# Attention keys tiled at multiples of 128, edges turned as 37x37 products, turns in three groups per head pair

### What is the reference?

```python
h = jnp.concatenate([h, txt], axis=1)          # 37 + 512 = 549 tokens, 4 batches
q = jnp.einsum('ntc,hdc->nhtd', x, w_q)        # 16 heads of 64; k and v likewise
a = jnp.einsum('nhtd,nhsd->nhts', q, k) * scale
a = jnp.where(causal[None, None, :, :], -jnp.inf, a)
a = jax.nn.softmax(a, axis=3)
y = jnp.einsum('nhts,nhsd->nthd', a, v).reshape(n, t, -1)
return y @ w_o
```

### What was edited?

Key tiles now begin at multiples of 128: four of 128 and a last one of 37, while the query tiles stay as they were. Full 128x128 turns go to the part of a block below the diagonal; the 37x37 corners that are left are turned by a matmul with a slice of the identity, five for each head. The turns of a pair run in three groups, keys 0, then keys 1 and 3, then keys 2 with the corners, each copied out by two instructions for group 1 and 2. All three are made ahead of the next pair's scores, and the order of scores and weighings behind them is new. The turned probabilities of a pair get one buffer that holds all key tiles; the low half of the expert weights is written over its source to make room. Score tile 1 is 166 columns wide and no longer padded to 256.

```diff
+KSTART = [128 * j for j in range(NT)]
+KSIZE = [min(128, T - 128 * j) for j in range(NT)]
+EDGE = T - KSTART[-1]
+KSPAN = T + EDGE
+KBACK = KSPAN - 128
+TGROUPS = [(0,), (1, 3), (2,)]
-NTURN = NT
+NTURN = 3
...
-            es_lo = sb("es_lo", [128, 2, 512], F32R)
-            probT = shared[:, 0:2048].rearrange("p (a h n) -> p a h n", a=2, h=2)
-            probT0 = sb("probT0", [T0, 2, T0])
+            def probT(h, j, lo, hi):
+                at = KSPAN * j if h == 0 else T + KBACK * (NT - 1 - j)
+                return shared[0:KSIZE[j], at + lo:at + hi]
...
-                        parts = [(0, HT), (HT, TP)] if wide else [(0, max(n, 256) if i else n)]
+                        parts = [(0, HT), (HT, TP)] if wide else [(0, n)]
...
-                    def turn_p(b, p, j):
+                    def turn_p(b, p, group):
...
-                            pe.wait_ge(turn_done[h], 1 + at_pair * NTURN + j)
-                            for i in reversed(range(max(j, 1), NT)):
...
-                                mm = nc.tensor.transpose(
-                                    turned[h][0:SIZE[j], at:at + 128],
-                                    prob[:, p % 2, h, P_AT[i] + START[j]:P_AT[i] + START[j] + SIZE[j]],
-                                    ident[:, :])
+                            pe.wait_ge(turn_done[h], 1 + at_pair * NTURN + group)
+                            at = 0
+                            for j in TGROUPS[group]:
+                                for i in reversed(range(j + 1, NT)):
...
+                                    mm = nc.tensor.transpose(
+                                        turned[h][:, at + (i - j - 1) * 128:at + (i - j) * 128],
+                                        prob[:, p % 2, h, P_AT[i] + KSTART[j]:P_AT[i] + KSTART[j] + 128],
+                                        ident[:, :])
+                                at += (NT - 1 - j) * 128
+                            if group == NTURN - 1:
+                                pe.wait_ge(norm_done, (at_pair + 1) * len(BY_POOL))
+                                pe.sem_inc(passed_pe, 1)
+                                for k in range(NT):
+                                    j = NT - 1 - k if h else k
+                                    rows = SIZE[j]
+                                    mm = nc.tensor.matmul(
+                                        turned[h][0:EDGE, at + k * EDGE:at + (k + 1) * EDGE],
+                                        prob[0:rows, p % 2, h, P_AT[j] + KSTART[j]:P_AT[j] + KSTART[j] + EDGE],
+                                        ident[0:rows, rows - EDGE:rows], start=True, stop=True)
                             mm.then_inc(turn_ready[h], 1)
-                    def turn_first(b, p):
...
                     def weigh(b, p, j):
...
-                            pe.wait_ge(turn_done[h], 1 + at_pair * NTURN + j + 1)
+                            pe.wait_ge(turn_done[h], 1 + at_pair * NTURN + (NTURN if j else 1))
...
+                        lo = max(KSTART[j], T0)
...
-                            mm = nc.tensor.matmul(y_text[64 * h:64 * h + 64, at:512], v[0:SIZE[j], j, cols],
-                                                  probT[0:SIZE[j], j % 2, h, 0:512 - at],
+                            mm = nc.tensor.matmul(y_text[64 * h:64 * h + 64, lo - T0:512], v[0:KSIZE[j], j, cols],
+                                                  probT(h, j, lo - KSTART[j], T - KSTART[j]),
                                                   start=(j == 0), stop=(j == NT - 1))
...
                             turn_p(b, p, 1)
-                            turn_first(b, p)
                             weigh(b, p, 0)
-                            for j in range(NT):
-                                if more:
-                                    scores(fr, nxt, NT - 1 - j)
-                                if j + 2 < NT:
-                                    turn_p(b, p, j + 2)
-
-                                if j + 3 < NT:
-                                    weigh(b, p, j + 1)
-                                elif j + 2 > NT - 1:
-                                    weigh(b, p, j)
+                            turn_p(b, p, 2)
+                            if more:
+                                scores(fr, nxt, 4)
+                            weigh(b, p, 1)
+                            weigh(b, p, 2)
+                            if more:
+                                scores(fr, nxt, 3)
+                            weigh(b, p, 3)
+                            if more:
+                                scores(fr, nxt, 2)
+                                scores(fr, nxt, 1)
+                            weigh(b, p, 4)
                             weigh_first(b, p)
+                            if more:
+                                scores(fr, nxt, 0)
...
                             take_turned(b, p, 1)
-                            take_first(b, p)
+                            take_turned(b, p, 2)
                             for j in range(NT):
-                                if j + 2 < NT:
-                                    take_turned(b, p, j + 2)
                                 if more:
                                     expo(fr, nxt, NT - 1 - j)
...
-                    def take_turned(b, p, j):
+                    def take_turned(b, p, group):
...
-                        dve.wait_ge(turn_ready[1], at_pair * NTURN + j + 1)
-
-                        dve.wait_ge(pv_done, 1 + at_pair * NT + j - 1)
-                        w = 512 - (START[max(j, 1)] - T0)
-                        nc.vector.tensor_copy(probT[0:SIZE[j], j % 2, 1, 0:w],
-                                              turned[1][0:SIZE[j], 0:w]).then_inc(turn_done[1], 1)
+                        dve.wait_ge(turn_ready[1], at_pair * NTURN + group + 1)
+
+                        dve.wait_ge(pv_done, 1 + at_pair * NT)
+                        at = 0
+                        for j in TGROUPS[group]:
+                            w = (NT - 1 - j) * 128
+                            ins = nc.vector.tensor_copy(probT(1, j, EDGE, EDGE + w), turned[1][:, at:at + w])
+                            at += w
+                        if group == NTURN - 1:
+                            src = turned[1][0:EDGE, at:at + NT * EDGE].rearrange("p (k n) -> p k n", k=NT)
+                            ins = nc.vector.tensor_copy(edges[1][0:EDGE], src)
+                        ins.then_inc(turn_done[1], 1)
...
                             take_turned(b, p, 1)
+                            take_turned(b, p, 2)
...
                             for j in range(NT):
                                 if more:
                                     masked(fr, nxt, NT - 1 - j)
-                                if j + 2 < NT:
-                                    take_turned(b, p, j + 2)
```

More of the change, by code:

```diff
@@ L173, in fusion_block_kernel @@
             x2T = sb("x2T", [128, CC, TP])
-            shared = sb("shared", [128, 3328])
+            shared = sb("shared", [128, NT * KSPAN + 1024])
             es_hi = sb("es_hi", [128, 2, 512], F32R)
-            es_lo = sb("es_lo", [128, 2, 512], F32R)
             whi, wlo = (w[:, :].rearrange("p (m c n) -> p m c n", m=3, c=CC) for w in (weights_a, weights_b))
@@ L183, in fusion_block_kernel @@
             prob = sb("prob", [128, 2, 2, P_LEN])
-            probT = shared[:, 0:2048].rearrange("p (a h n) -> p a h n", a=2, h=2)
-            es_raw = shared[:, 2048:3072].rearrange("p (a n) -> p a n", a=2)
-            probT0 = sb("probT0", [T0, 2, T0])
+            es_raw = shared[:, NT * KSPAN:NT * KSPAN + 1024].rearrange("p (a n) -> p a n", a=2)
+            def probT(h, j, lo, hi):
+                at = KSPAN * j if h == 0 else T + KBACK * (NT - 1 - j)
+                return shared[0:KSIZE[j], at + lo:at + hi]
+            edges = [shared[:, 0:NT * KSPAN].rearrange("p (k n) -> p k n", k=NT)[:, :, 0:EDGE],
+                     shared[:, T:T + NT * KBACK].rearrange("p (k n) -> p k n", k=NT)[:, :, 0:EDGE]]
             yT = sb("yT", [128, NPAIR, TP])
@@ L245, in fusion_block_kernel @@
             wo_hi, wo_lo, yhi_done, ylo_done = (sem(n) for n in ("wo_hi", "wo_lo", "yhi_done", "ylo_done"))
-            first0_ready, first0_done = sem("first0_ready"), sem("first0_done")
+            edge_zero = sem("edge_zero")
             start = Frame(FIRST, 0, 1, 0, values_apart=True)
@@ L341, in store_piece @@
                         sp.wait_ge(es_lo_done, n + 1)
-                        for half, t in enumerate((es_hi, es_lo)):
-                            sp.dma_start(wsplit[half, e, k], t[:, n % 2, :].bitcast(F32)
-                                         ).then_inc(es_out[n % 2], 16)
+                        for half, t in enumerate((es_hi[:, n % 2, :].bitcast(F32), es_raw[:, n % 2, :])):
+                            sp.dma_start(wsplit[half, e, k], t).then_inc(es_out[n % 2], 16)
                     def store_batch(b):
@@ L358, in _ @@
                     for dst in (x2rows, ysum):
```

(73 more changed lines are left out.)

### What does the profiler show before the change?

How to read it: one execution, slowest core, us unless ns; L and a number is a source line. 1 busy time by engine, 2 the same in 40 slices (tenths; PEclk the granted TensorE clock), 3 DMA queues, 4 the chain that set the end, 5 groups by cost and what they waited for, 6 DMA issues and landing times. The chain is left out here.

```text
span 948.6 us, 19393 instructions
## 1 busy us (share of the span) xinstructions
PE 854.0 (90%) x5952; PEld 652.3 (69%) x5952; DVE 540.0 (57%) x1562; ACT 432.6 (46%) x1188; POOL 384.0 (40%) x460
## 2 busy tenths in 40 slices
PE   4999999989999998999999999998079998999992
PEld 3766666777666686666668767747078887888882
DVE  2776666745666664666767566645643443444441
ACT  2357767505767631777671466751003322223220
POOL 1045646303646420556550233421153444455541
PEclk9999999999999997999999999989558999999997
DMA  9503232311233311232421000001782666543334
GB/s 223 158 2 121 81 134 91 101 61 39 98 125 99 113 57 61 68 123 79 134 82 59 21 2 2 1 1 45 259 288 46 178 178 178 146 88 59 55 47 115
DMA packets 57346, 90.52 MB, mean 95 GB/s; under 512 B 5974, under 2 KB 27080, under 8 KB 57192
## 3 DMA queue, kind: packets, MB, share of 16 engines
q1 hardware_dynamic: 49176, 78.16, 25.1%
q0 software_dynamic: 8064, 11.02, 6.9%
HBM read 53.11 MB, written 37.68 MB: 96 GB/s over the span
## 5 line engine op out<-in xcount | busy, mean ns | idle before, releaser
L406 POOL TENSOR_TENSOR prob<-prob,share 128x549 f32<-128x549 f32 (+4 forms) x288 | 188.1, 676 | 296.2 <-DVE share L910 292.0
L716 ACT ACTIVATE prob<-prob,low 128x549 f32<-128x549 f32 (+4 forms) x320 | 169.2, 530 | 29.0 <-DVE low L904 26.2
L904 DVE CUSTOM_DVE_ANT_0 prob<-work,mask 128x552 f32<-128x552 f32 (+4 forms) x320 | 133.1, 459 | 38.9 <-PE work L544 33.9
L564 PE MATMUL turned<-ident,prob 128*128 128x128 f32 (+1 forms) x896 | 138.1, 285 | 4.3 <-DVE shared L928 2.0
L593 PE MATMUL y_text<-shared,v_mem 37*64 37x512 f32 (+4 forms) x640 | 133.2, 494 | 0.0
L564 PEld LDWEIGHTS turned<-ident,prob 128*128 128x128 f32 (+1 forms) x896 | 99.9, 136 | 34.0 <-issue 22.8
L726 ACT ACTIVATE shared<-turned 37x512 f32<-37x512 f32 (+4 forms) x160 | 74.6, 466 | 91.1 <-PE turned L564 90.0
L1210 POOL DMA_INDIRECT ysum<-yb,row x42 | 66.5, 1583 | 109.3 <-DMA ysum<-yb,row 87.5
L544 PEld LDWEIGHTS work<-qk_hi 64*128 64x128 f32 (+1 forms) x384 | 34.1, 171 | 91.4 <-DVE low L904 43.7
L864 DVE TENSOR_TENSOR qk_lo<-work,qk_hi 128x552 fp32r<-128x552 f32 x64 | 46.9, 732 | 85.3 <-ACT qk_hi L697 85.3
L481 PE MATMUL work<-xhi,weights_a 128*128 128x276 f32 x256 | 81.7, 319 | 11.7 <-issue 6.9
(11 more groups left out here) (190 smaller groups left out, 1809.0 us busy)
## 6 DMA issues: line engine op xcount, KB each, us to landing
ring<-wsplit SPq DMA_DIRECT2D x16, 1536.0 KB, 9.3
wsplit<-es_hi SPq DMA_DIRECT2D x48, 256.0 KB, 2.1
wsplit<-es_lo SPq DMA_DIRECT2D x48, 256.0 KB, 2.4
shared<-_L_ffn_kernel_gating_EDF SPq DMA_DIRECT2D x16, 256.0 KB, 2.8
shared<-in_L_ffn_kernel_up_EDF SPq DMA_DIRECT2D x16, 256.0 KB, 2.9
shared<-in_L_ffn_kernel_down_EFD SPq DMA_DIRECT2D x16, 256.0 KB, 2.9
out<-ysum SPq DMA_DIRECT2D x1, 2196.0 KB, 8.9
acc<-in_txt SPq DMA_DIRECT2D x4, 512.0 KB, 8.8
```

Source lines behind the costliest of these rows:

```text
L406: nc.gpsimd.tensor_tensor(rows, rows, share[0:SIZE[i], p % 2, i, h:h + 1].to_broadcast([SIZE[i], SEEN[i]]), ALU.mult).then_inc(norm_done, 1)
L564: mm = nc.tensor.transpose(turned[h][0:SIZE[j], at:at + 128], prob[:, p % 2, h, P_AT[i] + START[j]:P_AT[i] + START[j] + SIZE[j]], ident[:, :])
L716: nc.scalar.activation(rows, rows, ACT.Exp, scale=-1.0, bias=low[0:SIZE[i], p % 2, i, h:h + 1], accum_out=total[0:SIZE[i], p % 2, i, h:h + ...
L904: nc.vector.tensor_tensor_reduce(dst, src, m, 1.0, 3.0e38, ALU.add, ALU.min, low[rows, p % 2, i, h:h + 1]).then_inc(unit_free, 1)
```

### How long did it take before?

| | |
|---|---|
| time, median of 3 (lowest to highest) | 949.75 us (948.79 to 950.5) |
| the profiled execution: its time / its span | 950.31 us / 948.6 us |
| TensorE matmul busy | 854.0 us (90%) |
| TensorE weight load busy | 652.3 us (69%) |
| VectorE busy | 540.0 us (57%) |
| ScalarE busy | 432.6 us (46%) |
| GpSimd busy | 384.0 us (40%) |
| granted TensorE clock, mean | 0.945 |

### What was predicted before the run?

The prediction took the loop of TensorE's run to the widest scores and the softmax behind it as the bound: 14.8 us per pair, 0.2 us more than before, +6 us over 31 pairs, so 956 us, range 930 to 974 us.

### Did it help?

The kernel now needs 9.0% more time.

The changed kernel takes 1035.85 us (median of 4, 1030.12 to 1038.06) against 949.81 us: 1.0898 times the time before, with a 95% interval of 1.0852 to 1.0943. It is slower by 86 us, more than the range of the prediction held.

The account below looks back on a forecast made before the run.

Parts of the forecast that it names:

- the softmax loop takes over: Per head pair: VectorE and ScalarE's mask and exponential chain, not TensorE, sets the pace; 14.8 us, 0.2 us more than before.
- TensorE's saving: Per head pair: fewer full turns (1.07 us) and narrower weighings (0.7 us), less 1.0 us net for edge products; 0.7 to 0.8 us.
- 6.05: Softmax, from the start of the widest mask until the next Q product may reuse its bank: about 6.05 us.
- 7.54: TensorE from Q to the end of the widest scores, read from the kernel before: 7.54 us.
- 1.53: Work moved ahead of the widest scores: four full turns (0.53 us) and the edge products (1.0 us net).
- the 0.3 us of shorter waits: TensorE from Q to the end of the widest scores: some 0.3 us of shorter waits was expected to go out.
- The rival of 924 us: Edge products overlap at half cost, softmax chain tightens without turn copies, about 0.8 us per pair lands; chance of faster 0.33.

### Why the prediction had the direction and missed the size

The main cause: the change puts all turns of a head pair ahead of the next pair's widest scores. TensorE's run from Q to these scores and the softmax of VectorE and ScalarE behind them stand one after the other in a loop, and the change moves work from beside the softmax into that run. With the third turn group put back behind the widest scores, and the weighings placed around the scores to fit, the kernel took 943.25 us instead of 1035.85 us, with all the new products in it. So the order costs 93 us, and what is left of the change wins some 6 us against 949.81 us. Of the two moves it is the turns that count: with the weighings alone at those places the kernel took 1014.64 us (one execution), and putting the third turn group back as well took the pair at the full clock from 16.36 to 14.48 us.

- *Right: the softmax loop takes over, and TensorE's saving is not paid out.* In the changed kernel TensorE waits 2.1 us per pair for VectorE's masks, which wait for the exponentials. With the corner products left out, 1.23 us less of TensorE work in each pair, the kernel took 997.21 us (one execution), a pair became 1.19 us shorter in the mean, and the waits stayed at 66 us. With the weighings alone at other places, a pair at the full clock took 16.36 us, the same as in the changed order with its waits filled by spare turns, so it is not they that hold the softmax up.

- *Wrong in size: the loop.* The prediction added it up as 6.05 + 7.54 + 1.53 - 0.3 = 14.82 us per pair: the softmax up to the next Q product, TensorE from Q to the end of the widest scores, the work moved into that run, less some waits. At the full clock (spare turns in the waits) it measured 16.36 us. The missing 1.54 us have three parts. From the widest mask to the next Q product 6.05 us were given; it was about 6.36 us (299.93 to 306.29 us in the changed kernel). Between the end of the widest scores and the start of the mask nothing was given; it was 0.27 us (299.66 to 299.93 us). From Q to the end of the widest scores 8.77 us were given and 9.72 us measured: the third turn group costs 1.93 us, or 1.73 us when the 0.2 us of the two small turns that go are taken off, where 1.53 us was counted; the 0.3 us of shorter waits that were subtracted did not come; and the first turn group took 1.24 us instead of 0.8 us at the full clock. The loop of the prediction left GpSimd out: the turns paused until its products of the same pair came to their end (up to 299.57 us, for turns that began at 298.75 us). Over 31 pairs 1.54 us is 48 us.

- *Missed: the clock.* The prediction counted all TensorE work at the clock of the kernel before, and had no term for a fall. Behind waits of 0.86 and 1.20 us, with 0.9 us of work between them, the granted clock fell to 0.50, in 27 of 28 pairs and for some 3 us in most: the eight turns of the first group then took 1.56 us. With the waits filled by spare turns the clock stayed at 1.00 in all of them and the kernel took 1003.56 us: 32 us. The Trainium skill, page "TensorE: Matmul & The Clock Gate", section "What's actually happening", says that the clock follows how busy the engine has been lately. The trace agrees: 0.50 behind the two waits, 1.00 with the waits filled.

- *The sum.* The forecast of 956 us, with 48 us for the loop and 32 us for the clock, comes to 1036 us. That it meets the measured time within 1 us is partly luck, since the loop is priced by one pair: at the ends of a batch pairs went from 17.1 to 18.8 us at the full clock, and in the last batch from 14.1 to 15.6 us.

- *Right in part: what TensorE would save.* The prediction put it at 0.7 to 0.8 us per pair. With the third turn group put back and the weighings placed to fit, where the clock holds, TensorE was busy for 829.4 us against 854.0 us before, 0.77 us over each of 32 pairs; but only some 6 us of it came off the time. The rival of 924 us, in which the saving lands, needed the loop to become shorter when the turn copies leave it. They had only filled time in which VectorE waits for ScalarE (0.53 us before, 1.00 us now, ahead of the first reciprocal), so taking them out shortened nothing.

What stays open: why the loop is still 14.48 us long with the third turn group put back, hardly below the 14.60 us of before. And the third group was not moved with the weighings left in the order of the change.

### What carries over to other kernels?

Where TensorE hands work to a chain on other engines and waits for its result, draw the loop before counting busy time: work ahead of the hand-over counts, work behind it is free until the chain is done. Here 1.23 us taken out ahead of it won 1.19 us per pair in the mean, while 24.6 us less TensorE work, with turns and scores interleaved again, won some 6 us in all. And price a new wait of TensorE twice: by its length, and by the clock behind it, which was more than a third of this loss.

### What did the runs show of the hardware?

Two waits of 0.86 and 1.20 us in a pair of 17 us, one soon after the other, were enough to bring the clock from the 2.4 to the 1.2 GHz level in 27 of 28 pairs. The same sum of waits in other places (1.00, 0.85 and 0.28 us, with work of other lengths between) left the clock up in 19 of 28 pairs: 0.921 in the mean against 0.887. A single wait of 1.18 us in the kernel before, ahead of 319.92 us, left it at 1.00 in every microsecond up to 325 us. Fifteen spare turns of the identity in each pair, useless in themselves, held the clock at 1.00 and made the kernel 32 us faster.

The score products of 166 columns, no longer padded to 256, were no slower: their three passes start 0.18 and 0.11 us apart (303.76, 303.94, 304.05 us), where the padded ones started 0.23 and 0.11 us apart (314.06, 314.29, 314.40 us). A corner product of 37 columns is two records, and ten records took 0.60 us (297.14 to 297.74 us).
